# Two attention and mixture-of-experts layers: each layer's first expert block is loaded and run ahead of the router's table

### What does this kernel compute?

```python
x = x + L0_xattn(layernorm(x), ctx, ctx, mask)
x = x + L0_ffn(layernorm(x), gate_w, wg, wu, wd)   # sum over the top 2 of 8: gain * wd(silu(wg x) * (wu x))
x = x + L1_xattn(layernorm(x), ctx, ctx, fside, fside, fside)
x = x + L1_ffn(layernorm(x), Wg, W1, W2)           # pos = running count of each expert; kept where pos < 640
```

### What does the change do?

The first block of expert 0 always lies in rows 0 to 255 of `rows`, so its address is constant. Those rows are blanked ahead of the scatter. From the counts of expert 0 after two and after three groups (`needed`), SyncE works out which groups' scatters fill the block, waits for those and loads it, before the table exists. TensorE turns it and runs it between the last positions and the table. All padding stores stand behind this load, and block 1's load behind block 0's results. In layer 0 the key folding moves into the end of the attention; expert 0's last weight chunks are split on GpSimd earlier, and expert 1's first three chunks in the attention's tail. The weights' order becomes down, gate, up.

```diff
-        L[0].chunks = [(a[w], 1024 * i, 2048 * n + 1024 * i) for n, w in enumerate(("wg", "wu", "wd")) for i in range(2)]
+        L[0].chunks = [(a[w], 1024 * i, 2048 * n + 1024 * i) for n, w in ((2, "wd"), (0, "wg"), (1, "wu")) for i in range(2)]
...
             def clear_padding(l):
 
-                def clear(e, signal):
+                sp.wait_ge(S(l.r + "_table"), 2)
+
+                sp.wait_ge(S(l.r + "_xraw"), 16)
+                with sp.Fori(0, E) as e:
                     row = sp.value_load(table[l.n][0:1, bass.ds(e + TB_PAD, 1)], min_val=0, max_val=E * REGION - BLK)
                     sp.dma_start(rows[bass.ds(row, BLK), :].rearrange("(p s) d -> p (s d)", p=P),
-                                 zeros[:, :]).then_inc(S(signal), 16)
+                                 zeros[:, :]).then_inc(S(l.r + "_padded"), 16)
+
+            def blank_first_block(l):
+
+                sp.dma_start(rows[0:BLK, :].rearrange("(p s) d -> p (s d)", p=P), zeros[:, :]).then_inc(S(l.r + "_padded"), 16)
+
+            def load_first_block(l):
 
                 sp.wait_ge(S(l.r + "_table"), 1)
-                clear(0, l.r + "_padded_first")
-                with sp.Fori(1, E) as e:
-                    clear(e, l.r + "_padded")
+                for n in range(2):
+                    sends = sp.value_load(needed[l.n][0:1, n:n + 1], min_val=16 * GT * TOP, max_val=16 * GT * TOP * 2)
+                    wait_counted(sp, S(f"{l.r}_scattered{n}"), sends)
+                sp.dma_start(x_raw[:, :, :].bitcast(F32), rows[0:BLK, :].rearrange("(h p) d -> p h d", p=P)).then_inc(S(l.r + "_xraw"), 16)
...
                 fetch(L[0], 0, n)
+            blank_first_block(L[0])
             for g in range(NG - 1):
+                if g == NG - 2:
+                    for n in range(STAGES, k0):
+                        fetch(L[0], 0, n)
                 sp.wait_ge(S("a0_x"), 2 * (g + 1))
                 keep_rows(L[0], g, "r0_kept")
-            for n in range(STAGES, k0):
-                fetch(L[0], 0, n)
 
             sp.wait_ge(S("a0_st"), 20 * NG)
+            for b in range(B):
+                sp.dma_start(ctx1[:, b], a["ctxT"][b].rearrange("(k p) s -> p k s", p=P)).then_inc(S("ld_k1"), 16)
+            sp.dma_start(w_sb["Wk"][:, :, :], a["Wk"].rearrange("(k p) n -> p k n", p=P)).then_inc(S("ld_k1"), 16)
+            for n in ("Bk", "Bq", "BvT"):
+                sp.dma_start(bcol[n][:, :], a[n]).then_inc(S("ld_kv1"), 16)
+            sp.dma_start(w_sb["WvT"][:, :, :], a["WvT"].rearrange("(k p) n -> p k n", p=P)).then_inc(S("ld_kv1"), 16)
+            for n in range(STAGES):
+                fetch(L[0], 1, n)
             sp.dma_start(phi[:, :, :], a["phi"].rearrange("(t p) s -> p t s", p=P)).then_inc(S("ld_phi"), 16)
             sp.wait_ge(S("a0_x"), 2 * NG)
             keep_rows(L[0], NG - 1, "r0_kept")
-            for b in range(B):
-                sp.dma_start(ctx1[:, b], a["ctxT"][b].rearrange("(k p) s -> p k s", p=P)).then_inc(S("ld_kv1"), 16)
-            for n in ("Bq", "Bk", "BvT"):
-                sp.dma_start(bcol[n][:, :], a[n]).then_inc(S("ld_kv1"), 16)
-            for n in ("Wk", "WvT"):
-                sp.dma_start(w_sb[n][:, :, :], a[n].rearrange("(k p) n -> p k n", p=P)).then_inc(S("ld_kv1"), 16)
+            load_first_block(L[0])
+            for n in range(STAGES, k0):
+                fetch(L[0], 1, n)
             clear_padding(L[0])
-            for n in range(STAGES):
-                fetch(L[0], 1, n)
             sp.dma_start(w_sb["Wv"][:, :, :], a["Wv"].rearrange("(k p) n -> p k n", p=P)).then_inc(S("ld_v1"), 16)
             sp.dma_start(brow["Bv"][:, :], a["Bv"].unsqueeze(0).broadcast_to([P, D])).then_inc(S("ld_v1"), 16)
-            for n in range(STAGES, k0):
-                fetch(L[0], 1, n)
+            sp.wait_ge(S("r0_padded"), 16 * (E + 1))
+            blank_first_block(L[1])
...
+            load_first_block(L[1])
             clear_padding(L[1])
...
+                if g == 0:
+                    pool.wait_ge(S(r + "_padded"), 16)
                 pool.wait_ge(S(r + "_xp"), g + 1)
                 pool.wait_ge(S(r + "_slot"), g + 1)
+                if g >= 2:
+                    pool.wait_ge(S(f"{r}_scattered{g % 2}"), 16 * GT * TOP)
...
+                if g == 0:
+                    low_parts(L[0], 0, 0, range(0, 2))
                 if g == 1:
+
                     pool.wait_ge(S("a0_st"), 20 * (NG - 1))
-                    low_parts(L[0], 0, 0, range(0, STAGES))
+                    low_parts(L[0], 0, 0, [2])
+                    for n in range(STAGES, len(L[0].chunks)):
+                        high_part(L[0], 0, 0, n)
+                        low_parts(L[0], 0, 0, [n])
...
+                if g == 2:
+                    last = mm(l.filled(), onesb[:, :], cumb[:, 2:4, 0], True, True)
+                last.then_inc(S(l.r + "_pos_ps"), 1)
...
+            def project_folded_keys():
+
+                pe.wait_ge(S("ld_k1"), 3 * 16)
+                pe.wait_ge(S("r0_lg"), NG - 1)
+                for b, bank in enumerate(K1_BANKS):
+                    for oc in range(KC):
+                        for kc in range(KC):
+                            last = mm(ps[:, bank, oc * SK:(oc + 1) * SK], w_sb["Wk"][:, kc, oc * P:(oc + 1) * P], ctx1[:, b, kc, :], kc == 0, kc == 1)
+                last.then_inc(S("kv_ps"), 1)
...
+                    project_folded_keys()
                     turn_out(g, 0)
                 weigh_values(g, 2)
                 if g:
                     route_positions(L[0], g - 1)
                 if not more:
+                    pe.wait_ge(S("keys_out"), 3)
                     project_out(g, 0)
                 weigh_values(g, 3)
+            fold_gate()
             turn_out(NG - 1, 1)
             pe.wait_ge(S("a0_oev"), 4 * NG - 1)
             turn_rows(NG - 1, range(0, 2), 4)
...
             route_rows(NG - 1, range(0, 2), NG)
             turn_rows(NG - 1, range(2, GT), 4)
             route_rows(NG - 1, range(2, GT), NG + 1)
+            fold_keys()
             route_positions(L[0], NG - 1)
-            route_counts(L[0])
...
-                    turn_block(g + 1)
+                    if turn_next:
+                        turn_block(g + 1)
...
                 pe.sem_inc(S(r + "_down"), 1)
-                pe.wait_ge(S(r + "_table"), 1)
+                turn_block(0)
+                route_counts(l)
+                pe.wait_ge(S(f"w_ready{l.n}"), len(l.chunks))
+                if l.n == 0:
+                    pe.wait_ge(S("folded"), 5)
+                one_block(0, l.w(0)[:, 0, :], l.w(0)[:, 1, :], BLK, turn_next=False)
+                pe.wait_ge(S(r + "_table"), 3)
                 ends = [0] + [pe.value_load(tb[0:1, e:e + 1], min_val=1, max_val=MAXBLK) for e in range(1, E + 1)]
                 full_ends = [pe.value_load(tb[0:1, TB_FULL + e:TB_FULL + e + 1], min_val=0, max_val=MAXBLK - 1) for e in range(E)]
-                turn_block(0)
+                turn_block(1)
                 for e in range(E):
-                    first, full_end, end = ends[e], full_ends[e], ends[e + 1]
+                    first, full_end, end = ends[e] if e else 1, full_ends[e], ends[e + 1]
...
-            route_counts(L[1])
...
+            def keys_projected():
+
+                act.wait_ge(S("kv_ps"), 4)
+                act.wait_ge(S("ld_kv1"), 4 * 16)
+                for b, bank in enumerate(K1_BANKS):
+                    for oc in range(KC):
+                        last = act.activation(k1T[:, b, oc, :], ps[:, bank, oc * SK:(oc + 1) * SK], ACT.Identity, bias=bcol["Bk"][:, oc:oc + 1])
+                last.then_inc(S("keys_out"), 1)
+
+            def keys_folded():
+
+                act.wait_ge(S("fold_ps"), 1)
...
+                if not more:
+                    centre_queries()
                 if g:
                     gates(L[0], g - 1)
                 low_outputs(g, 1)
                 if more:
                     maxima_turned(g + 1)
                 else:
+                    keys_projected()
                     out_turned(g, 0)
                 low_outputs(g, 2)
                 low_outputs(g, 3)
                 if not more:
+                    act.wait_ge(S("w_hi0"), len(L[0].chunks))
+                    for n in range(2):
+                        high_part(L[0], 1, 1, n)
                     out_turned(g, 1)
             rows_turned(NG - 1, range(0, 2), 4, NG)
+            high_part(L[0], 1, 1, 2)
             rows_turned(NG - 1, range(2, GT), 4, NG + 1)
             normalise_rows(NG - 1)
             gates(L[0], NG - 1)
...
+            keys_folded()
...
+                def first_block():
+
+                    act.wait_ge(S(r + "_xbT_ps"), 2)
+                    act.copy(xbT[:, :, :, :].rearrange("p a b c -> p (a b c)"), psh[:, 6, :]).then_inc(S(r + "_xbT"), 1)
...
+                    act.wait_ge(S(r + "_carried"), 1)
+                    act.wait_ge(S(r + "_down"), 2)
+                    evict_results(0)
```

(154 more changed lines are left out.)

99 lines of the change are left out of this document (62 added, 37 removed).

### Where does the old version spend its time?

One profiled execution on the slowest core, in us unless ns is written; L12 is line 12 of the kernel. 1 busy time (PEld: TensorE's weight loads), 2 busy tenths in 40 slices (PEclk: granted clock), 3 DMA queues, 4 the chain that ended last, 5 costly groups with the idle time before them and its releaser, 6 DMA issues.

```text
span 880.5 us, 19050 instructions
## 1 busy us (share of the span) xinstructions
PE 705.2 (80%) x6278; PEld 555.4 (63%) x6278; DVE 547.9 (62%) x1322; ACT 401.6 (46%) x721; POOL 304.2 (35%) x306
## 2 busy tenths in 40 slices
PE   5677696989666799999998999995861199898991
PEld 4333453645355689898897898994540177677771
DVE  7768576887855545647657566457695355656441
ACT  1135466576523433646445446443543054536331
POOL 7505401406337422222121132233067423434342
PEclk9789799988775899999999999997765599999997
DMA  4562200601524542526344644415032655554332
GB/s 140 109 147 59 54 8 24 182 24 50 154 90 158 177 128 36 172 47 174 93 114 120 175 87 117 104 28 182 25 120 83 200 150 133 127 133 110 64 55 40
DMA packets 68418, 92.24 MB, mean 105 GB/s; under 512 B 14442, under 2 KB 54435, under 8 KB 68348
## 3 DMA queue, kind: packets, MB, share of 16 engines
q1 hardware_dynamic: 41788, 63.37, 24.4%
q0 software_dynamic: 14592, 16.24, 10.5%
q10 hardware_dynamic: 11968, 11.72, 5.2%
HBM read 64.21 MB, written 29.87 MB: 107 GB/s over the span
## 4 chain that ended last, share of the span: by engine, by line
PE 52%; DVE 18%; issue 10%; ACT 7%; POOL 5%; DMA 4%; ACTq 2%; DVEq 0%; POOLq 0%; SPq 0%
PE ps L686 49%; POOL rows L632 3%; DVE probs L1737 2%; DVE mx L1602 2%; DMA out_x<-keys,row_to 2%; ACT probs L1194 2%; ACT expo L1191 1%; DVE keys L1815 1%; PE ps L934 1%; ACT probs L1276 1%; DVE probs L1820 1%; DVE keys L1794 1%; DVE stats L1394 1%; DMA probs<-rows 1%; ACT probs L1272 1%
## 5 line engine op out<-in xcount | busy, mean ns | idle before, releaser
L1815 DVE TENSOR_TENSOR keys<-probs,ps 128x512 f32<-128x512 f32 x122 | 82.9, 687 | 175.7 <-PE ps L686 93.8
L686 PE MATMUL ps<-keys,slot 128*128 128x256 f16 (+1 forms) x1440 | 146.3, 263 | 2.5 <-DVE keys L1794 2.3
L686 PE MATMUL ps<-keys,probs 128*128 128x256 f16 (+1 forms) x1488 | 139.5, 255 | 5.4 <-DVE probs L1416 4.0
L686 PEld LDWEIGHTS ps<-keys,slot 128*128 128x128 f16 x1440 | 127.9, 99 | 19.7 <-issue 5.0
L686 PEld LDWEIGHTS ps<-keys,probs 128*128 128x128 f16 x1488 | 124.2, 98 | 19.3 <-issue 7.5
L1272 ACT ACTIVATE probs<-ps 128x512 f32<-128x512 f32 x122 | 71.6, 598 | 114.5 <-PE ps L686 90.9
L576 POOL DMA_INDIRECT attended<-keys,row_to x42 | 66.1, 1575 | 159.4 <-ACT keys L1285 136.0
L1285 ACT ACTIVATE keys<-ps,carried 128x256 f32<-128x256 f32 x80 | 33.6, 470 | 119.0 <-POOLq L581 42.9
L1820 DVE TENSOR_TENSOR probs<-keys,probs 128x512 f16<-128x512 f32 x122 | 83.2, 688 | 3.3 <-ACT probs L1276 1.7
L1276 ACT CAST probs<-keys 128x512 f16<-128x512 f32 x122 | 74.9, 615 | 21.7 <-DVE keys L1815 21.7
L1737 DVE TENSOR_TENSOR probs<-expo,probs 128x512 f16<-128x512 f32 x80 | 60.8, 771 | 33.3 <-ACT probs L1194 33.0
(11 more groups left out here) (285 smaller groups left out, 1154.0 us busy)
## 6 DMA issues: line engine op xcount, KB each, us to landing
inbox<-in_W SPq DMA_DIRECT2D x24, 512.0 KB, 4.7
probs<-rows ACTq DMA_DIRECT2D x44, 260.0 KB, 2.9
inbox<-in_wg SPq DMA_DIRECT2D x16, 512.0 KB, 5.3
inbox<-in_wu SPq DMA_DIRECT2D x16, 512.0 KB, 4.8
inbox<-in_wd SPq DMA_DIRECT2D x16, 512.0 KB, 4.1
rows<-zeros SPq DMA_DIRECT2D x16, 260.0 KB, 2.5
x<-in_x SPq DMA_DIRECT2D x4, 512.0 KB, 6.3
q_out<-queries SPq DMA_DIRECT2D x8, 256.0 KB, 2.1
```

Of the source, the lines that this page charges most:

```text
L686: return pe.matmul(o, l, r, start=start, stop=stop, **kw)
L1815: dve.tensor_tensor(h32[:, j % 2, :], s_act[:, j % 2, :], ps[:, 2 * (j % 2) + 1, :], ALU.mult).then_inc(S(r + "_h32"), 1)
```

### What were the times without the change?

| what | value |
|---|---|
| time, median of 3 runs | 882.77 us (881.74 to 883.51) |
| the profiled execution | 882.24 us, span 880.5 us |
| TensorE matmul busy | 705.2 us, 80% |
| VectorE / ScalarE / GpSimd busy | 547.9 / 401.6 / 304.2 us |
| share of the chain that ended last: TensorE / VectorE / issue / GpSimd | 52% / 18% / 10% / 5% |

### What did the forecast say?

TensorE was taken to bound the expert phases, the change acting on the gap ahead of each: 882.8 - 14 (layer 0) + 1.5 (attention tail) - 3.5 (layer 1) = about 867 us, range 857 to 877.

### Faster or slower?

Change in run time: -0.42%.

| | before | with the change |
|---|---|---|
| time, median of 16 runs | 881.94 us | 878.07 us |
| ratio to before, 95% interval | | 0.9958 (0.9944 to 0.9971) |
| the profiled execution / its span | 882.24 / 880.5 us | 878.22 / 876.5 us |
| TensorE / VectorE / ScalarE / GpSimd busy | 705.2 / 547.9 / 401.6 / 304.2 us | 699.8 / 545.9 / 402.1 / 333.7 us |
| chain that ended last: TensorE / VectorE / issue / GpSimd | 52 / 18 / 10 / 5% | 51 / 21 / 9 / 3% |

The change saves 3.9 us where 15.8 were forecast. One of the runs before, at 939.79 us, was in a slow state and is left out of the ratio. The first view is the chain of the changed kernel, 286 to 302 us (start, duration, what); it answers to the earlier trace rows.

What follows compares the result with a forecast made beforehand.

Steps and rivals of the forecast that it cites:

- The first block's load lands near 264 to 268: Layer 0, block 0: load lands near 264 to 268, products start near 270 instead of 291.74 and end near 286.
- The second block's load is issued at about 288.5: Layer 0, block 1: load issued about 288.5, ready about 294, products start near 294 instead of 308, gaining 14 us.
- The experts behind carry the gain to the end: Experts after the first blocks: busy with products, they should carry the summed gain to the end, about 867 us.
- 1 to 2 us charged for extra work in the attention tail: Attention tail: key folding moves into TensorE's waits; extra scalar and vector work costs 1 to 2 us, 1.5 in the sum.
- Layer 1: 9 us if two groups fill the first block, about 1 us if the third is needed; 3 to 4 taken: Layer 1, block 1: starts near 703 instead of 712 with two groups; group 2 needed shrinks the gain; 3.5 in the sum.
- The rival, late loads holding up the attention's last group: Attention tail: late layer-1 key or expert 1 weights delay the last router 15 to 20 us; about 886 us, slower 0.06.

### Why was the prediction wrong: two waits between the first two blocks, one of them not seen?

**Main cause.** The kernel gained 3.9 us where 15.8 were forecast, because the blocks behind the early one did not follow it. In layer 0 the first block starts 19.8 us sooner (271.97 instead of 291.74), but the second only 9.8 us sooner (299.68 instead of 309.45), because behind the first block's last product (289.25) TensorE stands idle for 8.5 us. Two things fill that gap side by side. TensorE's own queue reads sixteen block limits from the table into registers, 287.1 to 297.7, ahead of the second block's turn. And the second block's load is issued only at 290.36, behind the first block's results, and takes 6.34 us because the next expert's weights are being fetched. Taking away one changes nothing in the distance between the two blocks: with the fetches held back the load took 2.94 us, the second block came 27.8 us after the first and the kernel took 877.44 us; with the load issued before the results, 27.9 us and 878.4 us; with the reads moved away alone, the load held the turn, and the second block came 27.5 us after the first, as with the change (27.7). With both away it came 19.2 us after it, and then the third block's products stood still for 3.79 us, since GpSimd was at other work and had not yet added the first block's results. This settles the gap; the time of a kernel without it was not measured, as those that moved the reads paid 0.5 to 2.0 us at thirteen of fourteen changes of expert (892.07 us with the reads moved, 885.61 us with load and fetches moved too). In layer 1 the early block gives nothing: it needs the third group's scatter and holds back the counts, and the same two waits follow it.

**The steps, in order.**

- *The first block's load lands near 264 to 268, its products start near 270 and end near 286.* Nearly: the load was issued at 259.49 and landed 2.8 us later, and the products ran from 271.97 to 289.25, 2 and 3 us late. They start directly behind the table's last step, since VectorE gives the products' credits behind its wait for the table. With these credits given ahead of the counts the first block started at 268.57 and the kernel took 873.66 us, a ratio of 0.9903 to before against 0.9958.
- *The second block's load is issued at about 288.5, and "landing, turning and evicting until about 294"; 14 us gained.* This is the step that failed first: the second block started at 299.68, 5.7 us late. Its load was issued 1.9 us later, took 6.34 us instead of the 2.94 read off the kernel before (3.4 us more), and 1.07 us of register reads were still to come when it had landed; turning and evicting took 0.7 us less than assumed. The start before was misread too: the second block began at 309.45, not near 308, so that 9.8 us were gained. The load's time was taken from a stretch in which it hardly met weight fetches (they began at 286.48, it landed at 287.39). The reads were not counted: in the kernel before they ran from 277.3 to 289.8, in the wait for scatters and load, and only their last 2.44 us stood on the path. Those could be seen beforehand, as from the landing at 287.39 to the first product at 291.74 there are 4.35 us, of which turn and eviction take 1.90.
- *The experts behind carry the gain to the end.* Missed: the mean granted clock was 0.65 in the idle gap and 0.78 during the second block, between the two levels of 1.2 and 2.4 GHz (0.5 and 1); the block's first 96 products took 13.50 us against 10.64 in the block after, at 1.00. That is 2.9 us; at the end of layer 0 6.5 us are left. The kernel before paid for a start at the lower clock once, in its first block (12.19 us); now the first block (12.02) and the second both pay. The price is not fixed: with the fetches held back the gap was as long, 8.50 us, and the same products took 11.94 us at 0.89. What sets it stays open.
- *1 to 2 us charged for extra work in the attention tail.* Not seen: the counts' matmul behind the last positions came at 267.40 instead of 268.63, and between 265.4 and 267.9 in the six other kernels with this tail.
- *Layer 1: 9 us if two groups fill the first block, about 1 us if the third is needed; 3 to 4 taken.* The third was needed (the load was issued at 677.05, right behind a scatter that landed at 676.34), and it was worse than 1 us: of the 6.5 us by which layer 1 began sooner, 3.5 were left at its second block and 4.0 at the end. The counts stand behind the first block's turn and came at 680.71 (681.28 before, and 674.27 with layer 1 put back to its old order), and between the blocks there was the same gap, 9.64 us, with a load of 6.26 us and 2.47 us of reads behind its landing. With the old order the second block started at 709.09 instead of 708.74, its products took 5.41 us instead of 6.86, and the kernel took 876.38 us (ratio 0.9935 against 0.9958, intervals that overlap). So the early block in layer 1 gives nothing. That some of layer 1's loss is again a load beside weight fetches (6.79 us there in the old order, 3.19 in the kernel before) is read from the traces and was not isolated.

The rival, late loads holding up the attention's last group, did not happen, as its counts came sooner than before. The sum forecast 15.8 us and 3.9 came: about 4 us lost ahead of the second block, 3 in it and behind it, 6 in layer 1 (2.5 lost instead of 3.5 gained), less the charge that was not due.

The Trainium skill, "Trainium Kernel Development and Optimization", section Key Constraints, says that DMAs issued from the SP, ACT and POOL queues all run on the same 16 DMA engines and interleave, and that issuing from several saves only issue time. The traces agree: the load from ScalarE's queue took 6.34 us beside SyncE's fetches and 2.94 us with them held. "DMA: Bandwidth & Descriptors" of the Trainium skill, section "Latency and other measured facts", gives about 600 ns as the floor of a `tensor_load`. The trace has a whole read, with its register operation and assertion, near that, at about 0.66 us; most of the loads themselves lie under it, at 0.30 us, and for them the trace decides.

### What carries over to other kernels?

When work is pulled ahead, list for each engine's queue everything between the last early instruction and the next one, register reads too: what used to be hidden in the wait is then on the path. An idle time that ends in "issue" on TensorE is worth a look at the sequencer's rows, which no busy share counts. Where two waits of like length lie side by side, an experiment that removes one and shows nothing clears neither; remove both, and then look for the third, as here GpSimd's adding.

### What did the runs show of the hardware?

- A 260 KB block load took 2.7 to 2.9 us by itself. Beside fetches of three 512 KB weight pieces, issued up to 2.6 us before it, it took 5.8 to 6.7 us in layer 0 of four kernels (6.34 in the change).
- Sixteen register reads from an SBUF table took TensorE's queue 10.6 us. Made two per expert between the experts, they left TensorE idle for 0.5 to 1.2 us at a change of expert in layer 0.
- An idle gap of 7.9 to 8.8 us ahead of the second block made its first 96 products take 11.94 us (mean granted clock 0.89) to 13.57 us (0.77) in six kernels; with the gap closed they took 10.65 us at 1.00.
